# Loading a first batch and a first weight as one tile and three tiles, in place of two and two

### Which function is being tuned?

```python
def _L0_cond_ref(Efou, y, weight):
    ys = y * scale
    d = rsqrt(einsum('bi,io->bo', ys * ys, weight * weight) + EPS)
    return einsum('bsi,io->bso', Efou * ys[:, None, :], weight) * d[:, None, :]

def _L1_cond_ref(x, ada_emb, base_up, base_down, ln_gamma, ln_beta, W1, bias1, W2, bias2):
    c = layernorm(ada_emb) * ln_gamma + ln_beta
    w = gelu(c @ W1 + bias1) @ W2 + bias2
    a1, b1, a2, b2 = [t.reshape(B, D, R) for t in split(w, 4)]
    mid = x @ base_down + einsum('btr,blr->btl', einsum('btd,bdr->btr', x, a2), b2)
    mid = gelu(mid)
    return x + mid @ base_up.T + einsum('bkr,btr->btk', a1, einsum('blr,btl->btr', b1, mid))

x = x + _L0_cond_ref(x, cond_1024, L0_cond_weight)   # x (16, 512, 512) float32
x = x + _L1_cond_ref(x, cond_1024, ...)              # W2 (512, 16384) float32
```

### Which lines change?

The two transfers of x's first batch and the two of w0 carry one tile (256 KB) and three tiles (768 KB), in place of two and two (512 KB each). The order stays x, w0, x, w0, and all else of the queue stays as it was. The host lays the rows out to suit, so that a partition's part of each transfer is one run of memory (2 KB and 6 KB, 4 KB before). ScalarE's waits for tiles 1, 2 and 3 name the second transfer; before, tile 1 came with tile 0.

```diff
+FIRST = (1, 3)
+FIRST_AT = (0, 1)
+FIRST_OF = (0, 1, 1, 1)
...
-def build(nc, x, cond, vecs, w0, base_up_t, base_down, w1, w2, bias1, bias2, out):
+def build(nc, x0, x1, cond, vecs, w0, base_up_t, base_down, w1, w2, bias1, bias2, out):
...
+            for n, (at, count) in enumerate(zip(FIRST_AT, FIRST)):
+                block = slice(at * P, (at + count) * P)
+                sp.dma_start(xt[:, 0, at:at + count], x0[block].rearrange("(p k) n -> p k n", p=P)).then_inc(x0_in[n], 16)
+                sp.dma_start(w0_raw[:, at:at + count], w0[block].rearrange("(p k) n -> p k n", p=P)).then_inc(w0_in[n], 16)
             for n in range(NT // PAIR):
-                sp.dma_start(xt[:, 0, PAIR * n:PAIR * (n + 1)], x[0, n]).then_inc(x0_in[n], 16)
-                sp.dma_start(w0_raw[:, PAIR * n:PAIR * (n + 1)], w0[n]).then_inc(w0_in[n], 16)
-            for n in range(NT // PAIR):
-                sp.dma_start(xt[:, 1, PAIR * n:PAIR * (n + 1)], x[1, n]).then_inc(x1st_in[n], 16)
+                sp.dma_start(xt[:, 1, PAIR * n:PAIR * (n + 1)], x1[n]).then_inc(x1st_in[n], 16)
...
             for k in range(NT):
                 act.wait_ge(ys_ready, 1)
-                act.wait_ge(x0_in[k // PAIR], 16)
+                act.wait_ge(x0_in[FIRST_OF[k]], 16)
                 xs_high(0, k)
-                act.wait_ge(w0_in[k // PAIR], 16)
+                act.wait_ge(w0_in[FIRST_OF[k]], 16)
                 copy(w0_hi[:, k, :], w0_raw[:, k, :], w0_hi_ready)
...
+def first_rows(v):
+
+    v = v.reshape(NT, P, v.shape[-1])
+    return np.concatenate([v[at:at + n].transpose(1, 0, 2).reshape(n * P, -1) for at, n in zip(FIRST_AT, FIRST)])
```

More of the change, by code:

```diff
@@ L182, in build @@
         vecs_in = sem("vecs_in"); cond_in = sem("cond_in"); bias1_in = sem("bias1_in"); bias2_in = sem("bias2_in")
-        w0_in = [sem(f"w0_in{n}") for n in range(NT // PAIR)]
-        x0_in = [sem(f"x0_in{n}") for n in range(NT // PAIR)]
+        w0_in = [sem(f"w0_in{n}") for n in range(len(FIRST))]
+        x0_in = [sem(f"x0_in{n}") for n in range(len(FIRST))]
         x1st_in = [sem(f"x1st_in{n}") for n in range(2)]; w1_in = sem("w1_in"); down_in = sem("down_in"); up_in = sem("up_in")
@@ L949 @@
     shared = {
-        "w0": by_pairs(np.asarray(L0_cond_weight)),
+        "w0": np.ascontiguousarray(first_rows(np.asarray(L0_cond_weight))),
         "base_up_t": np.ascontiguousarray(np.asarray(L1_cond_base_up).T),
@@ L962 @@
         in_maps.append({
-            "x": by_pairs(x_t[own]),
+            "x0": np.ascontiguousarray(first_rows(x_t[c * NB])),
+            "x1": by_pairs(x_t[c * NB + 1]),
             "cond": np.ascontiguousarray(cond[own]),
```

### What did one profiled run look like?

One profiled execution on the slowest core, in us unless ns is written; L12 is line 12 of the kernel. 1 busy time (PEld: TensorE's weight loads), 2 busy tenths in 40 slices (PEclk: granted clock), 3 DMA queues, 4 the chain that ended last, 5 costly groups with the idle time before them and its releaser, 6 DMA issues.

```text
span 133.3 us, 2114 instructions; the slowest of 8 cores (130.7 to 133.3 us)
## 1 busy us (share of the span) xinstructions
PE 120.1 (90%) x799; PEld 83.0 (62%) x799; DVE 100.2 (75%) x252; ACT 40.2 (30%) x73; POOL 15.2 (11%) x20
## 2 busy tenths in 40 slices
PE   6619999999999999999999789979999999996760
PEld 6517858586848585858667356645855588755540
DVE  3079746994599999995462788979999999828641
ACT  2169931455800411113540057025740010000000
POOL 7889910000000000000000000000000000000000
PEclk9965899999999999999999999999999999999999
DMA  2799999999978999999999999999999999999944
GB/s 79 224 291 344 310 316 307 377 315 329 359 248 327 329 334 271 328 386 337 332 337 347 332 349 364 317 339 347 371 349 317 361 347 344 339 338 313 352 181 157
DMA packets 8559, 42.15 MB, mean 316 GB/s; under 512 B 963, under 2 KB 963, under 8 KB 4582
## 3 DMA queue, kind: packets, MB, share of 16 engines
q1 hardware_dynamic: 8352, 41.95, 92.7%
q10 hardware_dynamic: 198, 0.08, 0.2%
HBM read 39.93 MB, written 2.10 MB: 315 GB/s over the span
## 4 chain that ended last, share of the span: by engine, by line
PE 87%; DMA 6%; DVE 3%; issue 1%; ACT 0%; DVEq 0%; SPq 0%
PE ps L315 18%; PE ps L406 17%; PE ps L319 16%; PE ps L316 16%; DMA w_raw<-in_w 6%; PE ps L435 3%; PE ps L436 3%; PE ps L490 2%; PE ps L463 2%; PE ps L396 2%; PE ps L350 2%; PE ps L414 1%; PE ps L353 1%; DVE fac_rows L764 1%; PE ps L356 1%; DVE part_hi L763 1%
## 5 line engine op out<-in xcount | busy, mean ns | idle before, releaser
L315 PE MATMUL ps<-xs_hi,w_hi 128*128 128x512 f32 x60 | 25.1, 418 | 0.0
L751 DVE SCALAR_TENSOR_TENSOR products<-w_ring,h_rows 128x512 f32<-128x512 f32 x40 | 24.7, 690 | 0.0
L319 PE MATMUL ps<-xs_hi,w_lo 128*128 128x512 f32 x60 | 23.4, 391 | 0.0
L316 PE MATMUL ps<-xs_lo,w_hi 128*128 128x512 f32 x60 | 23.4, 391 | 0.0
L315 PEld LDWEIGHTS ps<-xs_hi,w_hi 128*128 128x128 f32 x60 | 11.3, 189 | 9.0 <-issue 5.3
L406 PE MATMUL ps<-w_ring,hidden 128*32 128x256 f32 (+2 forms) x232 | 16.5, 406 | 0.0
L315 PE MATMUL ps<-x_hi,down_hi 128*128 128x512 f32 x32 | 13.0, 407 | 0.0
L319 PEld LDWEIGHTS ps<-xs_hi,w_lo 128*128 128x128 f32 x60 | 11.3, 188 | 2.5
L316 PEld LDWEIGHTS ps<-xs_lo,w_hi 128*128 128x128 f32 x60 | 11.3, 188 | 2.2 <-issue 0.2
L319 PE MATMUL ps<-x_hi,down_lo 128*128 128x512 f32 x32 | 12.5, 391 | 0.0
L316 PE MATMUL ps<-x_lo,down_hi 128*128 128x512 f32 x32 | 12.5, 390 | 0.0
(11 more groups left out here) (118 smaller groups left out, 172.3 us busy)
## 6 DMA issues: line engine op xcount, KB each, us to landing
w_ring<-in_w SPq DMA_DIRECT2D x21, 1024.0 KB, 15.3
late_ring<-in_w SPq DMA_DIRECT2D x5, 1024.0 KB, 17.1
w_sb<-in_w SPq DMA_DIRECT2D x3, 1024.0 KB, 14.5
w_raw<-in_w SPq DMA_DIRECT2D x3, 1024.0 KB, 11.9
xt<-in_x SPq DMA_DIRECT2D x4, 512.0 KB, 9.9
out<-xt SPq DMA_DIRECT2D x8, 256.0 KB, 3.0
w_raw<-in_w SPq DMA_DIRECT2D x2, 512.0 KB, 8.7
w_raw<-in_base_down SPq DMA_DIRECT2D x1, 1024.0 KB, 10.6
```

The costliest lines, as they stand in the source:

```text
L315: pe.matmul(bank, w[0], m[0], start=start, stop=False)
L316: pe.matmul(bank, w[0], m[1], start=False, stop=False)
L319: return pe.matmul(bank, w[1], m[0], start=False, stop=stop)
L751: dve.scalar_tensor_tensor(out=products[:, summed[0] % NB], in0=homes[HOME[slot]][:, g * DIM:(g + 1) * DIM], scalar=1.0, in1=h_rows[:, b], ...
```

### How fast was the old version?

| what | us |
|---|---|
| time, median of 3 runs (lowest, highest) | 135.72 (135.58, 136.28) |
| profiled execution: its time | 135.18 |
| its slowest core's span (core 0) | 133.3 |
| spans of cores 0 to 7 | 133.3, 130.8, 131.0, 132.5, 132.9, 130.7, 132.9, 130.8 |
| granted TensorE clock, cores 0 to 7 | 0.974, 0.985, 0.994, 0.987, 0.985, 0.986, 0.987, 0.987 |
| TensorE busy, core 0 | 120.1 (90%) |
| transfers' share of 16 engines, main queue | 92.7% |
| core 6: first copy of x begins, first copy of w0 begins | 7.85, 8.83 |
| core 6: TensorE begins tile 0, tile 1, the sums of the squares | 9.60, 14.18, 17.26 |
| core 2: first copy of w0 begins, that of its third tile | 7.51, 11.36 |
| core 2: TensorE begins tile 0, tile 1, the sums of the squares | 8.28, 11.97, 15.46 |

### What did the forecast say?

It took core 0's head path (w0's first landing, ScalarE's copy, TensorE) as the bound: 0.93 us sooner, near 0.9 us gained there, less on other cores, so about 0.5 us (0.4%): 135.2 us, range 134.3 to 136.7.

### What happened to the run time?

New time over old: 1.0067, so slower.

The changed kernel is slower, by 0.7%: the ratio of its time to that of the kernel before is 1.0067, with a 95% interval of 1.0042 to 1.0091. The profiled executions took 136.51 us after and 135.18 us before.

What follows compares the result with a forecast made beforehand.

Steps and rivals of the forecast that it cites:

- The rival: From a follow-up run, not the prediction: ScalarE's one tile more behind the late landing costs 0.7%, 136.5 us; no chance given.
- The start of tile 0 comes 0.93 us sooner, at 8.42, held by the condition.: Kernel head, core 0: w0's tile 0 lands by 7.65, so TensorE starts at 8.42 in place of 9.35.
- Tile 0's twelve matmuls run at the low clock for 5.29 us.: TensorE, tile 0 on core 0: granted clock 0.53, 5.29 us, ending at 13.71.
- Tile 1 lands near 12.21 and the last square ends at 16.69.: ScalarE at the head: w0's tile 1 copied by 12.84; one more 1.67 us period puts the last square at 16.69.
- Tile 1 and the transposes take 3.01 us.: TensorE after tile 0: 3.01 us as before, so the sums of the squares begin at 16.72, not 17.65.
- The strongest way to a slower end: TensorE idle before tile 1, clock falls, tile 1 5.3 us not 2.74, end near 136.9; slower by over 0.5%: chance 0.22.
- Core 2 loses 0.4 us, which does not matter.: Core 2's head: 11.36 + 4.48 = 15.84 against 15.46; the slowest core sets the time.
- The later reload of w0's buffer costs nothing.: Queue of transfers: w0's buffer reload is issued over a us later, into a full queue, at no cost.

Runs made afterwards that it cites:

- half-filled: Changed kernel with 8 matmuls on zeros between tile 0 and tile 1; ratio to the kernel before 1.0001 (0.9962 to 1.0039).
- the late copy alone: Kernel before, transfers unchanged, but ScalarE waits for the second transfers of x and w0 ahead of tile 1; ratio 1.0001 (0.9960 to 1.0042).
- the first series: Four kernels against the kernel before: eight zero matmuls in the gap 1.0001, x alone split 0.9934, w0 alone split 0.9982, only ScalarE's waits changed 1.0001.
- The second series: The changed kernel as it is, beside the same with 8 matmuls on zeros between tiles 0 and 1; no ratio of times, only profiles.
- the third: The changed kernel as it is, beside the same with 15 matmuls on zeros between tiles 0 and 1; ratios to the kernel before 1.0116 and 1.0061.

### Why was the prediction wrong?

The main cause of the slower time is the fall of TensorE's clock in a gap that the change opened. With one tile in the first transfers, tile 0 was multiplied by 9.00 us, but w0's tile 1 could be copied only at 12.32 us. TensorE was idle for 4.09 us, its granted clock fell from 1.00 to 0.50, and tile 1 with the transposes took 5.91 us in place of 3.01. Of these 2.90 us the clock has about 2.1: a core of the changed kernel that kept it took 3.84, the other 0.8 being mainly waits for VectorE's low part of tile 1 (0.4) and for ScalarE's last square (0.3). Without the fall the slowest core would have begun the sums of the squares near 13.09 + 3.84 = 16.93, ahead of the 17.65 of the kernel before, so the fall decides the sign. Two cores of one die in one execution of the changed kernel show it: with the fall 18.57 us to the sums of the squares and a span of 134.3, without it 16.20 and 131.8; 0.48 us of this difference is a later landing, 1.89 us the clock. Fifteen matmuls on zeros in the gap kept the clock up on every core and took the ratio to the kernel before from 1.0116 to 1.0061 in one series of runs. The rival, that ScalarE's longer queue of copies behind the later landing is the whole cost, was tried alone, with the kernel before and only its waits changed: the ratio was 1.0001 (0.9960 to 1.0042).

Point by point:

- *The start of tile 0 comes 0.93 us sooner, at 8.42, held by the condition.* This is the first step that failed. The prediction held the condition's vectors, 8 KB in ScalarE's queue, at their old landing. They landed 3.0 us after issue in place of 6.0 on the slowest core, 2.8 to 3.5 in place of 3.9 to 6.9 over the cores, and tile 0 began at 6.02. The landing of a small transfer moved with the size of the large one issued beside it: with x's first transfer alone at 256 KB it was 2.7 to 3.6 us, with w0's alone 3.4 to 6.5. The Trainium skill, "DMA: Bandwidth & Descriptors", section "Queues, rings and completion order", says that each transfer engine goes round the queues that have work, a whole packet at a time. The 3.0 against 6.0 us are in keeping with it, but no trace here shows the packets' order.
- *Tile 0's twelve matmuls run at the low clock for 5.29 us.* This is the step that turned the gain into a loss. The low clock had come from the idle stretch between the matmuls on zeros and tile 0, 3.93 us long before. With the start at 6.02 that stretch was gone: tile 0 ran at 1.00 in 2.98 us and ended at 9.00, not at 13.71. The kernel before had shown both cases: core 2, idle for 1.7 us, ran tile 0 in 2.98 us, and the other seven, idle for 1.8 to 3.9 us, took 4.4 to 5.3 us. The prediction thought the slow tile 0 would bridge the time to 12.84, when tile 1 is ready; the fast one did not.
- *Tile 1 lands near 12.21 and the last square ends at 16.69.* Right: its copy began at 12.32 and the last square ended at 16.16 + 0.62 = 16.78. With the clock kept, the sums would have begun just behind it, near 16.9, 2.1 us sooner than the measured 19.00; the half-filled and the filled gap gave 15.8 to 17.2 on the cores that kept it.
- *Tile 1 and the transposes take 3.01 us.* They took 5.91: about 2.1 us more for the clock, and 0.8 mainly for waits on tile 1's low part and on the last square. The Trainium skill, "TensorE: Matmul & The Clock Gate", section "HAM oscillation — how this bites in real kernels", describes a kernel whose waits for transfers let the clock fall before each tile, so that each tile starts cold. The trace agrees: 4.09 us idle, then 5.91 us at 0.50.
- *The strongest way to a slower end: TensorE idle before tile 1, its clock falls, tile 1 takes 5.3 us, 136.9 us.* It was this, and its price was near (136.51 us in the profiled execution). It was given the smallest chance, and it was bound to "cores that get through tile 0 quickly". Seen from the two failed steps, every core became such a core.
- *Core 2 loses 0.4 us, which does not matter.* It lost 3.2 us (sums at 18.60 in place of 15.39), and its span went from 131.0 to 134.4 us, 0.2 us under the slowest core's. (The table ahead of the prediction has 15.46 for core 2 before, and 17.26 for core 6; the trace has 15.39 and 17.19.)
- *The later reload of w0's buffer costs nothing.* In the kernel after TensorE waited for no transfer from the sums on at the slowest core, and 0.5 and 0.3 us on cores 5 and 7, where it waited for none before. With the gap filled by fifteen matmuls, in a later series, it waited up to 3.2 us. So the step held at the slowest core, and is open for a faster head.

The half of the change that is sound was not seen either: x alone in one and three tiles left w0's tile 1 beside tile 0, had a gap of at most 1.9 us, lost no clock in it, and took 0.9934 (0.9902 to 0.9967) of the time before.

### What carries over to other kernels?

A start that comes sooner is worth something only if the next operand keeps up. Before splitting a transfer to start early, take the new end of the first piece of work at both clock levels and compare it with the landing of the second piece: here tile 0 takes 2.98 us at the full clock and 5.29 at the low one, so the predicted start at 8.42 ends it at 11.4 or 13.7, and one at 6.02 at 9.0 or 11.3, against a landing near 12.3. In this kernel it paid to make x's first transfer, the one at the head of the queue, small and to leave w0 in two and two, so that the second tile of w0 still came early (0.9934); w0 alone in one and three tiles gave no clear gain (0.9982, 0.9956 to 1.0007). And do not hold the landing of a small transfer fixed when a large one beside it changes.

### What did the runs show of the hardware that was not expected?

- The same gap did not always cost the clock. In one execution of the changed kernel a core idle for 3.4 us kept 1.00, while a core idle for 3.6 us fell to 0.53 and two idle for only 3.0 us ran the next stretch at a granted 0.66. A gap of 2.0 us cost it with the late copy alone (granted 0.65 in the next stretch), while gaps of 2.3 to 2.6 us with w0 alone split did not. The Trainium skill, "TensorE: Matmul & The Clock Gate", section "What's actually happening", says that the window in which activity is watched runs freely and isn't reset by a kernel's start; cores that differ with nearly equal gaps fit this, but no trace here shows the window.
- In the first series all four kernels had stretches near 0.81 of full clock between 40 and 80 us, on every core (means of 0.82 to 0.91 over 40 to 60 us). The part after the sums took 118.1 us in place of 115.6 on the core shown, with no wait of TensorE for a transfer. The second series ran on the same chip, and the kernel with eight matmuls had no such stretch there, so the chip alone does not make it; what does stays open. The Trainium skill, "TensorE: Matmul & The Clock Gate", section "Seeing it yourself", tells of a limiter that takes a die to 13/16, or 0.81, when three of its cores run dense matmuls; the level agrees, but in the traces of the kernels before and after, of the kernel with eight matmuls in the second series and of both kernels of the third, eight cores run dense matmuls with the granted clock at 1.00 over these 40 us.
- An 8 KB transfer in ScalarE's queue landed 3.9 to 6.9 us after its issue in the kernel before, with 512 KB transfers started beside it in SyncE's queue. With x's first transfer at 256 KB it landed after 2.7 to 4.1 us in all seven traces, also with w0's at 512 KB; with x's at 512 KB and w0's at 256 KB it was 3.4 to 6.5.
